# Softmax max-subtraction on TensorE in two passes of 64-row matmuls

### What does this kernel compute?

```python
xq = jnp.einsum('btd,hrd->bthr', x, Q)
xk = jnp.einsum('bud,hrd->buhr', x, K)
scores = jnp.einsum('bthr,buhr->bthu', xq, xk) / sqrt(dim)
attn = jax.nn.softmax(scores, axis=3)
return jnp.einsum('bthu,bud,hde->bte', attn, x, VO)
```

### What does the change do?

`minus_max` of a pair used four matmuls of 128 rows and 128 columns for each head. Now `minus_max_rows` subtracts, for each head, the maxima of those queries whose row of `negm` lies in the head's own half of the rows, with 64-row matmuls of 128 columns that alternate between the two heads and banks; `minus_max_cross` does the other half, with the heads on exchanged rows. Between them there is a wait of TensorE on a semaphore that the rows pass raises, and in the order, in most pairs, the guard of the next pair. The last pair does its second half with a shorter `minus_max` of 128 rows. The rows pass waits for the maxima of both heads, where each head waited for its own. The lists of steps of TensorE, ScalarE and VectorE are ordered anew, and GpSimd's has one step moved; the first value step gets a wait on `xl` that has so far stood in `y`.

Of the lists only the parts of TensorE's are shown where the pairs 0 and 1 and the pairs 5 to 7 stand.

```diff
@@ -237,6 +237,7 @@
+        half_ps = sig("half_ps", HP - 1)
...
@@ -576,19 +577,49 @@
+            def score_half(j, tc, half):
+
+                return S[j][:].rearrange("p (u c h n) -> p u c h n", u=TC, c=TC, h=2)[:, :, tc, half, :]
+
+            def minus_max_rows(a, p):
+
+                pe.wait_ge(negm_sb.sem, negm_sb.value(a, 2 * p + 2))
+                for tc in range(TC):
+                    for j in range(2):
+                        r = slice(j * R, (j + 1) * R)
+                        ins = mm(score_half(j, tc, j), negm[r, p % 2, j, tc:tc + 1].to_broadcast([R, P]),
+                                 ident_bf[r, r].unsqueeze(1).to_broadcast([R, TC, R]),
+                                 start=False, stop=False, skip_group_check=True)
+                if p + 1 < HP:
+                    ins.then_inc(half_ps.sem, 1)
+
+            def minus_max_cross(a, p):
+
+                pe.wait_ge(half_ps.sem, half_ps.value(a, p + 1))
+                for tc in range(TC):
+                    for j in range(2):
+                        row = 1 - j
+                        r = slice(row * R, (row + 1) * R)
+                        ins = mm(score_half(j, tc, row), negm[r, p % 2, j, tc:tc + 1].to_broadcast([R, P]),
+                                 ident_bf[r, r].unsqueeze(1).to_broadcast([R, TC, R]),
+                                 start=False, stop=(tc == TC - 1), skip_group_check=True)
+                        if tc == TC - 1:
+                            ins.then_inc(s_ps.sem, 1)
+
             def minus_max(a, p, j):
 
-                wait(pe, negm_sb, a, 2 * p + j + 1)
-                for uc in range(TC):
-                    for tc in range(TC):
-                        c = uc * T + tc * P
-                        ins = mm(S[j][:, c:c + P], negm[:, p % 2, j, tc:tc + 1].to_broadcast([P, P]), ident_bf[:],
-                                 start=False, stop=(uc == TC - 1 and tc == TC - 1), skip_group_check=True)
+                r = slice((1 - j) * R, (2 - j) * R)
+                for tc in range(TC):
+                    ins = mm(score_half(j, tc, 1 - j), negm[:, p % 2, j, tc:tc + 1].to_broadcast([P, P]),
+                             ident_bf[:, r].unsqueeze(1).to_broadcast([P, TC, R]),
+                             start=False, stop=(tc == TC - 1), skip_group_check=True)
                 ins.then_inc(s_ps.sem, 1)
 
             def v_piece(a, n):
 
                 uc, nb = n // 4, n % 4
+                if n == 0:
+                    pe.wait_ge(xl_sb.sem, xl_sb.value(a))
                 if n < 2:
...
@@ -859,104 +890,105 @@
+                at(a, scores, 0)
+                at(a, minus_max_rows, 0)
+                at(a, guard, 1)
+                at(a, minus_max_cross, 0)
+                at(d, hidden2, 0, 0, low)
                 at(b, logits)
-                at(a, v_piece, 6)
-                at(a, scores, 0)
-                at(a, guard, 1)
-                at(a, minus_max, 0, 0)
-                at(a, minus_max, 0, 1)
-                at(d, hidden2, 0, 0, low)
                 at(a, y, 2)
                 at(a, v_piece, 7)
+                at(a, scores, 1)
+                at(a, minus_max_rows, 1)
+                at(a, guard, 2)
+                at(a, minus_max_cross, 1)
                 at(d, hidden2, 0, 1, low)
-                at(a, scores, 1)
-                at(a, guard, 2)
-                at(a, minus_max, 1, 0)
+                at(a, weigh, 0, 0)
...
+                at(a, scores, 5)
+                at(a, minus_max_rows, 5)
+                at(a, weigh, 4, 0)
+                at(b, x2_turned)
+                at(a, weigh, 4, 1)
+                at(c, ffn_gate_up, 1, low)
+                at(a, minus_max_cross, 5)
                 at(a, guard, 6)
-                at(a, scores, 5)
-                at(a, minus_max, 5, 0)
-                at(a, minus_max, 5, 1)
-                at(b, x2_turned)
-                at(a, weigh, 4, 0)
-                at(c, ffn_gate_up, 1, low)
-                at(a, y, 7)
                 at(b, keys_values, 0)
                 at(b, keys_values, 1)
-                at(a, weigh, 4, 1)
+                at(a, weigh, 5, 0)
+                at(a, y, 7)
+                at(b, linear_queries)
+                at(a, scores, 6)
+                at(a, minus_max_rows, 6)
+                at(b, key_value_sums)
+                at(a, guard, 7)
+                at(a, minus_max_cross, 6)
                 at(c, ffn_gate_up, 2, low)
-                at(b, linear_queries)
-                at(a, guard, 7)
-                at(a, scores, 6)
-                at(b, key_value_sums)
-                at(a, minus_max, 6, 0)
-                at(a, weigh, 5, 0)
                 at(b, linear_values)
+                at(a, weigh, 5, 1)
+                at(a, scores, 7)
+                at(a, minus_max_rows, 7)
+                at(b, o1_turned)
                 at(c, ffn_gate_up, 3, low)
-                at(a, minus_max, 6, 1)
-                at(a, weigh, 5, 1)
-                at(b, o1_turned)
-                at(a, scores, 7)
                 at(a, minus_max, 7, 0)
                 at(a, minus_max, 7, 1)
                 at(b, out_projection)
```

More of the change, by code:

```diff
@@ L489, in iteration @@
                 at(d, a2_low, 0)
+                at(d, a2_low, 1)
                 at(b, x1_low)
                 at(b, masked_weights)
-                at(d, a2_low, 1)
                 at(d, a3_low, 0)
@@ L861, in iteration @@
                 at(b, weigh, 6, 1)
+                at(a, y, 0)
                 at(d, hidden1, 0, 0, low)
-                at(a, y, 0)
+                at(d, hidden1, 0, 1, low)
+                at(d, hidden1, 0, 2, low)
                 at(b, weigh, 7, 0)
                 at(b, weigh, 7, 1)
-                at(d, hidden1, 0, 1, low)
-                at(d, hidden1, 0, 2, low)
-                at(d, hidden1, 0, 3, low)
                 at(a, v_piece, 0)
                 at(a, v_piece, 1)
+                at(d, hidden1, 0, 3, low)
@@ L871, in iteration @@
+                at(a, guard, 0)
+                at(a, v_piece, 2)
+                at(a, v_piece, 3)
+                at(a, y, 1)
                 at(d, hidden1, 1, 0, low)
                 at(d, hidden1, 1, 1, low)
-                at(a, v_piece, 2)
-                at(a, v_piece, 3)
                 at(d, hidden1, 1, 2, low)
-                at(a, guard, 0)
                 at(a, v_piece, 4)
-                at(b, x1_turned)
                 at(a, v_piece, 5)
                 at(d, hidden1, 1, 3, low)
-                at(a, y, 1)
@@ L882, in iteration @@
-                at(b, logits)
-                at(a, v_piece, 6)
-                at(a, scores, 0)
-                at(a, guard, 1)
-                at(a, minus_max, 0, 0)
-                at(a, minus_max, 0, 1)
-                at(d, hidden2, 0, 0, low)
+                at(a, v_piece, 6)
+                at(b, x1_turned)
+                at(a, scores, 0)
[3 more added lines that the diff above has]
+                at(d, hidden2, 0, 0, low)
@@ L889, in iteration @@
+                at(b, logits)
                 at(a, y, 2)
                 at(a, v_piece, 7)
+                at(a, scores, 1)
+                at(a, minus_max_rows, 1)
+                at(a, guard, 2)
+                at(a, minus_max_cross, 1)
                 at(d, hidden2, 0, 1, low)
-                at(a, scores, 1)
-                at(a, guard, 2)
-                at(a, minus_max, 1, 0)
+                at(a, weigh, 0, 0)
+                at(d, hidden2, 0, 2, low)
+                at(d, hidden2, 0, 3, low)
@@ L895, in iteration @@
                 at(b, shared_gate_up, 0)
-                at(a, minus_max, 1, 1)
                 at(b, shared_gate_up, 1)
                 at(a, y, 3)
[L899 to L904, removed]
                 at(a, weigh, 0, 1)
-                at(a, minus_max, 2, 1)
-                at(b, counts)
                 at(d, hidden2, 1, 0, low)
@@ L911, in iteration @@
                 at(d, hidden2, 1, 3, low)
-                at(a, y, 4)
+                at(b, counts)
+                at(a, scores, 2)
+                at(a, minus_max_rows, 2)
+                at(a, guard, 3)
+                at(a, minus_max_cross, 2)
                 at(a, weigh, 1, 0)
                 at(a, weigh, 1, 1)
+                at(a, y, 4)
+                at(d, last_layer, 0, low)
+                at(d, last_layer, 1, low)
                 at(a, scores, 3)
+                at(a, minus_max_rows, 3)
@@ L916, in iteration @@
                 at(a, guard, 4)
[L917 to L921, removed]
+                at(a, minus_max_cross, 3)
                 at(d, ffn_turned)
                 at(a, weigh, 2, 0)
+                at(a, y, 5)
                 at(a, weigh, 2, 1)
+                at(b, shared_down)
+                at(c, x3_turned)
+                at(a, scores, 4)
@@ L925, in iteration @@
+                at(a, minus_max_rows, 4)
                 at(a, guard, 5)
[L926 to L930, removed]
```

(202 more changed lines are left out.)

### Where does the old version spend its time?

The page is one execution under the profiler, slowest core; times in us unless marked ns, Lnnn a source line. Parts: engine busy times, 40 slices in busy tenths (PEclk is TensorE's granted clock), DMA queues, the critical chain, the costliest instruction groups (busy, mean ns, idle before and its releaser), DMA issues.

```text
span 2210.2 us, 58290 instructions
## 1 busy us (share of the span) xinstructions
PE 2123.5 (96%) x18891; PEld 1958.4 (89%) x18891; DVE 1476.9 (67%) x4957; ACT 1432.2 (65%) x2982; POOL 714.3 (32%) x989
## 2 busy tenths in 40 slices
PE   7899999999999999999999999999999999999965
PEld 6698998989999999999999999999999999999855
DVE  6576767767666667666666766666666766666641
ACT  5364666666676666666666667666667676667643
POOL 3141433424233323333333333333333333332233
PEclk9999999999999999999999999999999999999976
DMA  3140403214000000000000000000000000000000
GB/s 110 40 134 21 140 24 105 75 56 121 6 6 8 8 8 8 8 8 8 8 8 8 8 8 8 8 8 8 8 8 8 8 8 7 6 8 8 4 4 5
DMA packets 54291, 57.76 MB, mean 26 GB/s; under 512 B 5872, under 2 KB 51664, under 8 KB 54096
## 3 DMA queue, kind: packets, MB, share of 16 engines
q1 hardware_dynamic: 44880, 43.26, 6.7%
q10 hardware_dynamic: 9216, 12.59, 1.9%
HBM read 51.63 MB, written 4.19 MB: 25 GB/s over the span
## 4 chain that ended last, share of the span: by engine, by line
PE 87%; issue 5%; DVE 4%; ACT 2%; POOL 1%; DMA 0%; ACTq 0%; POOLq 0%; SPq 0%; PEld 0%; DVEq 0%; PEldq 0%
PE OO L615 20%; PE S L576 8%; PE S L585 6%; PE F L814 5%; PE F L817 5%; PE M L671 4%; PE Y L560 4%; PE Y L522 3%; PE Y L524 3%; PE Y L523 3%; PE S L522 3%; PE S L523 2%; PE S L524 2%; PE OO L522 2%; PE OO L524 2%
## 5 line engine op out<-in xcount | busy, mean ns | idle before, releaser
L615 PE MATMUL OO<-V,Ex 128*128 128x129 f32 x4096 | 525.5, 278 | 8.1 <-issue 5.8
L615 PEld LDWEIGHTS OO<-V,Ex 128*128 128x128 f32 x4096 | 488.5, 193 | 12.2 <-issue 8.6
L1011 ACT ACTIVATE Ex<-S 128x512 f32<-128x512 f32 x512 | 297.5, 594 | 202.8 <-PE S L585 199.6
L1324 DVE SCALAR_TENSOR_TENSOR acc<-OO,rden,acc 128x128 f32<-128x128 f32 x960 | 281.7, 344 | 9.4 <-DVE rden L1313 0.3
L1307 DVE TENSOR_REDUCE negm<-Y 128x2 bf16<-128x512 f32 x256 | 176.7, 690 | 162.6 <-PE G L560 157.0
L411 POOL TENSOR_TENSOR a2l<-FF,a2h 128x512 fp32r<-128x512 f32 x128 | 163.3, 1287 | 323.4 <-ACT a2h L1168 267.5
L1301 DVE TENSOR_TENSOR yl<-Y,yh 128x512 fp32r<-128x512 f32 x256 | 175.5, 686 | 119.3 <-ACT yh L998 119.0
L998 ACT ACTIVATE yh<-Y 128x512 fp32r<-128x512 f32 x256 | 153.1, 598 | 74.4 <-PE Y L524 49.7
L411 POOL TENSOR_TENSOR a1l<-wgu_in,a1h 128x384 fp32r<-128x384 f32 x128 | 129.3, 1011 | 183.1 <-ACT a1h L1023 183.1
L585 PE MATMUL S<-ident_bf,negm 128*128 128x128 bf16 x2048 | 184.8, 221 | 0.0
L1307 DVE TENSOR_REDUCE negm<-G 128x2 bf16<-128x512 f32 x256 | 174.5, 681 | 0.1
(11 more groups left out here) (269 smaller groups left out, 6008.6 us busy)
## 6 DMA issues: line engine op xcount, KB each, us to landing
wgu_in<-in_wgu SPq DMA_DIRECT2D x128, 192.0 KB, 2.3
wd_in<-in_wd ACTq DMA_DIRECT2D x64, 192.0 KB, 2.5
xT_in<-in_xT SPq DMA_DIRECT2D x32, 128.0 KB, 2.0
x_res<-in_x SPq DMA_DIRECT2D x32, 128.0 KB, 2.1
out<-yout SPq DMA_DIRECT2D x32, 128.0 KB, 1.8
stage_in<-in_h SPq DMA_DIRECT2D x8, 256.0 KB, 3.1
FF<-in_qk SPq DMA_DIRECT2D x4, 256.0 KB, 4.8
stage_in<-in_vo SPq DMA_DIRECT2D x4, 256.0 KB, 6.4
```

What stands on the lines that cost most here:

```text
L615: ins = mm(O[j][:, tc * T:tc * T + D + 1], Ex[:, p % 2, j, c:c + P], V[:, uc, h, :], start=(uc == 0), stop=(uc == TC - 1))
L1011: act_do(Ex[:, p % 2, j, :], S[j][:], ACT.Exp, scale=SCALE).then_inc(ex_sb.sem, 1)
L1324: v.scalar_tensor_tensor(out=acc[:, tc, :], in0=O[j][:, tc * T:tc * T + D], scalar=rden[:, j, tc:tc + 1], in1=(x_res if h == 0 else acc)[: ...
```

### How fast was the old version?

| | before |
|---|---|
| time, median of 3 (lowest to highest) | 2210.35 us (2206.61 to 2215.83) |
| the profiled execution: its own time, its span | 2211.96 us, 2210.2 us |
| TensorE matmul (PE) busy | 2123.5 us, 96% |
| TensorE weight load (PEld) busy | 1958.4 us, 89% |
| VectorE (DVE) busy | 1476.9 us, 67% |
| ScalarE (ACT) busy | 1432.2 us, 65% |
| GpSimd (POOL) busy | 714.3 us, 32% |
| chain that ended last, by engine | PE 87%, issue 5%, DVE 4%, ACT 2%, POOL 1% |

### Faster or slower?

Run time stayed within half a per cent, up by 0.45%.

| | before | after |
|---|---|---|
| time, median | 2211.14 us (8 runs) | 2221.36 us (8 runs) |
| ratio to before, 95% interval | | 1.0045 [1.0034, 1.0055] |
| span of the profiled execution | 2210.2 us | 2220.0 us |
| one steady iteration (start to start of `ffn_turned`) | 56.91 us | 57.49 us |

What follows compares the result with a forecast made beforehand. TensorE, busy for 96% of the span, was taken as the bound. Overlap saving 1.6 us an iteration, less operand-type changes 0.2, 64-row entries 0.4 and the wait 0.1, left about 0.9 us, or 29 us: 2182 us, between 2150 and 2216.

Steps and rivals of the forecast that it cites:

- The wait for the rows pass hides mostly behind the guard: Between the two max-subtraction passes: TensorE's wait is mostly covered by guard matmuls, costing 0.1 us an iteration.
- the 64-row matmuls of the two heads to overlap: Max-subtraction: the heads' matmuls on opposite row halves run together, saving 1.6 us an iteration, 51 us over 32.
- the rival by which each would need its own weight load: Max-subtraction: small bf16 matmuls don't overlap, saving nil, additions about 0.7 us an iteration, 2233 us; slower given 0.15.
- a change of operand type in each of eight pairs: Rows pass before the guard: adds one bf16/f32 switch a pair, 0.08 us each.
- two more entries into 64-row work: New order, pairs 5 and 6 broken by 128-row steps: eleven entries instead of nine, 0.4 us an iteration.
- one change of operand type less: Pairs whose heads stood apart lose one 0.08 us switch; net of added switches, about 0.2 us an iteration stays.

### Why was the prediction wrong?

The forecast was 2182 us, faster; the kernel took 2221.36 us, 0.45% slower than before.

The main cause is the wait that the change puts between the two passes. TensorE waits there for its own matmuls, so its instruction queue cannot run ahead, and in pair 4 a load of a flag with a branch stands right behind: 1.44 us of queue work, hidden before, exposed now. From the start of pair 4's second pass to the next matmul 1.51 us passed in a steady iteration, with four small matmuls in it. With pair 4 alone put into a form without the wait, and the order untouched, this fell to 0.51 us and the kernel took 2195.74 us, 0.6% faster than before; with one such wait added to the kernel before it took 2228.44 us, 0.9% slower. The wait in pair 4 thus costs about 24 us (ratios 1.0045 and 0.9937), although the form without it has more work on the array.

Point by point:

- "The wait for the rows pass hides mostly behind the guard; I allow 0.1 us" (of an iteration). This is the step that failed. The wait itself did hide: the guard starts at 1006.56 us, its second half at 1006.77, and the second pass follows at 1006.89 us, one usual step of 0.12 us later. But it was priced by the array's time alone, and not by what the queue behind it then can't do early. The loss was about 0.9 us an iteration, nearly all of it in pair 4: without that one wait TensorE was idle for 87.5 us in all, against 86.7 us before and 117.5 us with it.
- The forecast took the 64-row matmuls of the two heads to overlap, which was right, and the rival by which each would need its own weight load fell: ahead of the guard four stood for 0.09 us, where four of 128 rows had stood for 0.21 us. (Ahead of 128-row work they stood for 0.22 us, which takes in the way out of 64-row work.) With the new order alone (old max-subtraction, no such wait) the kernel took 2224.89 us; the 64-row form without the wait in pair 4 took 2195.74 us, so it saved 27 us by the ratios (1.0060 less 0.9937). The forecast's terms that belong to this step give about the same: 51 us of overlap, less 20 for a change of operand type in each of eight pairs (0.08 us each), 3 for the wait and 3 for pair 4's 128-row second pass, 25 us. The sum is near; its single terms were not measured.
- The order was priced at 0.4 us an iteration, 13 us, for two more entries into 64-row work. It cost 13 us (2224.89 us, ratio 1.0060), but that agreement is chance. The forecast also credited pairs whose two heads had stood apart with one change of operand type less; the old order has five such pairs, so by its own prices that is 0.4 us an iteration too, and it belongs to the order, which brings the heads together. The order was thus forecast to cost nothing on balance. This is the second step that failed. The 13 us are longer busy time of TensorE (2135.9 against 2123.5 us) and not waits; which of its steps take them stays open. One candidate is the way out of 64-row into 128-row work, for which the forecast had no term: in the run with the new order alone the last guard matmul starts at 1010.48 us and the subtraction at 1010.68, 0.20 us later where 0.12 is usual, and an iteration of the new order has eleven such ways out instead of nine (by the trace; an estimate of 0.08 us each for the two more, over 32 iterations, is 5 us).
- So of the 39 us between forecast and measurement about 27 lie in pair 4's second pass (as forecast it gains 3 us by its 64-row form, as measured it loses 24 by its wait) and 13 in the order. The three measured steps, 13 for the order, less 27 for the 64-row form, plus 24 for the wait, make up the measured 10 us by construction, since each run starts from the one before it; that is no further check.

### What carries over to other kernels?

A wait of TensorE on its own result can cost far more than the array's time shows: the queue stops there, and what is not array work behind it (a register load, a branch, semaphore instructions) loses its cover. Put such a wait where nothing but array work follows, or choose a form that needs none, even one that takes a little more array time. When a wait's named releaser is something that the step does not read, look for a fixed chain on the engine's own queue.

### What did the runs show of the hardware?

- Loading a flag into a TensorE register and branching on it, with three semaphore increments, took the queue 1.44 us from the load to the next weight load, in the kernel after and with pair 4's wait taken away, and 1.45 us in the kernel before with the wait added. Where the queue was ahead it cost the array 0 to 0.3 us (none in the kernel before; 0.51 us, some 0.23 of it matmuls, with pair 4's wait taken away).
- The queue went on 0.06 to 0.07 us after the matmul it waited for had ended by the trace, which models these ends: the rows pass ended at 1006.755 us, the next record stands at 1006.822; with a wait added to the kernel before, 1007.417 and 1007.479 us.
- Four bf16 matmuls of 64 rows and 128 columns, two on each half of the rows, stood for 0.09 us ahead of 64-row work (1006.47 to 1006.56) and for 0.22 us ahead of 128-row work (1001.91 to 1002.13); four of 128 rows for 0.21 us ahead of 128-row work.
